# A mixture layer that gathers normalised rows, a residual added earlier, and norms begun per reload

## The edit

The score's rows `xn[:, 2]`, group by group, go to `tokens_d` in place of `R`; ScalarE waits for the store of one group before it writes the next. The gathered rows need no norm: the statistics, roots and scalings of the 8 experts are gone. Six experts are gathered in one run. The expert's result is one addition (product plus `b2`), without the input; the input (`R`) is added to `X` in the retention stage by eight additions `add_feat`. After the reload the additions to `X` are placed among the first norms of the attention, and TensorE and ScalarE wait for the first alone.

```diff
--- before.py
+++ after.py
@@ -489,8 +489,7 @@
             return [ap[:, P * j:P * (j + 1)] for j in range(4)]
 
 
-        LN_MOE = 0
-        LN_ATT = LN_MOE + NE
+        LN_ATT = 0
         LN_TOP = LN_ATT + NG
         NK = LAYERS * NG
         PERIODS = NK + 9
@@ -598,8 +597,10 @@
             load("moe_w1", moe_w1[:], w["L0_ffn_w1"].rearrange("e k n -> k e n"))
 
 
-            sp.wait_ge(normed, after(norm_list.index(("y", NG - 1))))
-            sp.dma_start(tokens_d.rearrange("(t p) d -> p t d", p=P), R[:]).then_inc(tokens_out, 16)
+            for g in range(NG):
+                sp.wait_ge(normed, after(norm_list.index(("score", g))))
+                sp.dma_start(tokens_d.rearrange("(g t p) d -> p g t d", g=NG, p=P)[:, g],
+                             xn[:, 2, :].rearrange("p (t d) -> p t d", t=4)).then_inc(tokens_out, 16)
 
 
             sp.wait_ge(key_ok, 3)
@@ -821,11 +822,11 @@
 
             inputs_in(pe, "rest")
             def moe_transposes(e):
-                pe.wait_ge(ln_out, after(LN_MOE + e))
+                pe.wait_ge(routed_in[e], 64)
                 if e:
                     pe.wait_ge(routed_T, e)
                 for j in range(4):
-                    t = nc.tensor.transpose(ps_t4[:, P * j:P * (j + 1)], xn[:, e % 2, P * j:P * (j + 1)], ident)
+                    t = nc.tensor.transpose(ps_t4[:, P * j:P * (j + 1)], routed[e][:, P * j:P * (j + 1)], ident)
                 t.then_inc(routed_t, 1)
 
             def moe_hidden(e):
@@ -847,7 +848,7 @@
                     moe_transposes(e + 2)
                 pe.wait_ge(moe_h_sb, 4 * e + 4)
                 if e:
-                    pe.wait_ge(moe_y_sb, e)
+                    pe.wait_ge(moe_out, e)
                 for j in range(4):
                     for f in range(FF):
                         m = nc.tensor.matmul(ps_y4[:, P * j:P * (j + 1)], hid[:, e % 2, f, P * j:P * (j + 1)],
@@ -855,7 +856,7 @@
                 m.then_inc(moe_y_ps, 1)
 
 
-            pe.wait_ge(moe_added, NB)
+            pe.wait_ge(moe_added, 1)
             def projections(g):
                 u = g % 2
                 if g + 1 < NG:
@@ -1023,6 +1024,8 @@
                 if kind in ("in", "ffn", "score"):
                     i = ("in", "ffn", "score").index(kind)
                     act.wait_ge((in_turn, ffn_turn, score_turn)[i], after(k - 1))
+                    if kind == "score" and k:
+                        act.wait_ge(tokens_out, 16 * k)
                     dst = xn[:, i, :].rearrange("p (t d) -> p t d", t=4)
                 else:
                     dst = rows_of(R, k)
@@ -1127,7 +1130,7 @@
 
 
             nc.scalar.preload_act_table(ACT.Silu)
-            act.wait_ge(moe_added, NB)
+            act.wait_ge(moe_added, 1)
             def copy_att(G, u):
                 act.wait_ge(t4_ps, after(G))
                 nc.scalar.activation(xT[:, u, :], ps_t4[:, :], ACT.Copy).then_inc(t4_sb, 1)
@@ -1353,6 +1356,11 @@
                 x = flat(rows_of(X, k))
                 nc.vector.tensor_tensor(x, x, flat(rows_of(R, k)), ALU.add).then_inc(fin_x, 1)
 
+            def add_feat(k):
+                dve.wait_ge(normed, after(norm_list.index(("y", k))))
+                x = flat(rows_of(X, k))
+                nc.vector.tensor_tensor(x, x, flat(rows_of(R, k)), ALU.add).then_inc(feat_added, 1)
+
             def keep_scores(k):
                 dve.wait_ge(score_ps, after(k - NG))
                 nc.vector.tensor_copy(
@@ -1386,6 +1394,8 @@
                             stats_of(*x, last=x == max(batch, key=lambda x: ("ffn", "in", "first", "y", "fin", "score").index(x[0])))
                     if dv == 5 and batch:
                         moments(p + 2)
+                    if dv == 6 and NG <= p - 7 < NK:
+                        add_feat(p - 7 - NG)
                     if T < HD * NK:
                         scan_state(T)
                     if dv == 7 and 0 <= p - 1 < NK:
@@ -1536,31 +1546,17 @@
             dve.wait_ge(slot_hot_used, after(NT - 1))
             nc.vector.tensor_scalar(routed_token[:], ps_fm[:, 0:NT], -1.0, None, ALU.add).then_inc(slots_ok, 1)
 
-            def routed_norm(e):
-                dve.wait_ge(routed_in[e], 64)
-                ln_begin(dve, quarters(routed[e]), LN_MOE + e, e % 2)
-                if e >= 2:
-                    dve.wait_ge(routed_t, e - 1)
-                ln_end(dve, quarters(routed[e]), quarters(xn[:, e % 2, :]), LN_MOE + e, e % 2)
-            for e in range(3):
-                routed_norm(e)
             for e in range(NE):
-                if e + 3 < NE:
-                    routed_norm(e + 3)
                 dve.wait_ge(moe_y_ps, e + 1)
-                nc.vector.tensor_tensor(routed[e], routed[e], ps_y4[:, :], ALU.add).then_inc(moe_y_sb, 1)
-                dve.wait_ge(moe_y_sb, e + 1)
-                r = routed[e].rearrange("p (t d) -> p t d", t=4)
-                nc.vector.tensor_tensor(r, r, moe_b2[:, e, :].unsqueeze(1).to_broadcast([P, 4, P]),
-                                        ALU.add).then_inc(moe_out, 1)
-            flat = "p t d -> p (t d)"
-            for b in range(NB):
+                nc.vector.tensor_tensor(routed[e].rearrange("p (t d) -> p t d", t=4), ps_y4[:, :].rearrange("p (t d) -> p t d", t=4),
+                                        moe_b2[:, e, :].unsqueeze(1).to_broadcast([P, 4, P]), ALU.add).then_inc(moe_out, 1)
+            def add_moe(b):
                 dve.wait_ge(moe_back[b], 16)
-                x, r = [m[:, TPS * b:TPS * (b + 1), :].rearrange(flat) for m in (X, R)]
+                x, r = [m[:, TPS * b:TPS * (b + 1), :].rearrange("p t d -> p (t d)") for m in (X, R)]
                 nc.vector.tensor_tensor(x, x, r, ALU.add).then_inc(moe_added, 1)
-
-
-            dve.wait_ge(moe_added, NB)
+                dve.wait_ge(moe_added, b + 1)
+
+
             def att_begin(h, u):
                 ln_begin(dve, x_tiles(h, u), 2 * h + (LN_ATT + u), u)
             def att_end(h, u):
@@ -1577,11 +1573,15 @@
                                                    rows512[:, u, :], gamma[:, j:j + 1], beta[:, j:j + 1],
                                                    ALU.mult, ALU.add)
                 last.then_inc(qk_ready, 1)
+            add_moe(0)
             att_begin(0, 0)
             att_begin(0, 1)
+            add_moe(1)
             att_end(0, 0)
             att_begin(1, 0)
             att_end(0, 1)
+            add_moe(2)
+            add_moe(3)
             with dve.Fori(0, NG // 2 - 2) as h:
                 for u in range(2):
                     att_end(h + 1, u)
@@ -1863,7 +1863,8 @@
 
 
             pool.wait_ge(slots_ok, 2)
-            pool.wait_ge(tokens_out, 16)
+            pool.wait_ge(tokens_out, 16 * NG)
+            pool.wait_ge(feat_added, NG)
 
             def gather_routed(e):
                 for j in range(4):
@@ -1871,15 +1872,9 @@
                         out=routed[e][:, P * j:P * (j + 1)], out_offset=None, in_=tokens_d,
                         in_offset=bass.IndirectOffsetOnAxis(ap=routed_token[:, 4 * e + j:4 * e + j + 1], axis=0)
                     ).then_inc(routed_in[e], 16)
-            for e in range(2):
+            for e in range(6):
                 gather_routed(e)
-            for e in range(3):
-                ln_root(pool, 4, LN_MOE + e, e % 2)
-                gather_routed(e + 2)
-            gather_routed(5)
             for e in range(NE):
-                if e + 3 < NE:
-                    ln_root(pool, 4, LN_MOE + e + 3, (e + 1) % 2)
                 if e + 6 < NE:
                     gather_routed(e + 6)
                 pool.wait_ge(moe_out, e + 1)
```

More of the change, by code:

```diff
@@ L391, in mega_kernel @@
         moe_y_ps = sem("moe_y_ps")
-        moe_y_sb = sem("moe_y_sb")
+        feat_added = sem("feat_added")
         moe_out = sem("moe_out")
```

## What the kernel has to compute

```python
feat = x.reshape(-1, D)                      # 4096 rows of 128
norm = layer_norm(feat, ln_g, ln_b)
scores = norm @ centroids.T
sort_by_expert = balanced_assignment(scores) # 512 rows for each of 8 experts
routed = feat[sort_by_expert].reshape(E, C, D)
h = layer_norm(routed, ln_g, ln_b)
h = gelu(einsum('ecd,edf->ecf', h, w1) + b1)
h = einsum('ecf,efd->ecd', h, w2) + b2
out = routed + h
return out.reshape(T, D)[inv].reshape(x.shape)
```

## The kernel as it stood

| what | value |
| --- | --- |
| time, median of 3 (lowest to highest) | 1231.22 us (1227.11 to 1231.69) |
| the profiled execution's own time | 1235.03 us |
| its span | 1233.3 us |
| mean granted TensorE clock | 0.82 |
| busy of the span: TensorE, VectorE, ScalarE, GpSimd | 59%, 67%, 43%, 52% |
| chain that ended last: GpSimd, issue, VectorE, TensorE, DMA | 33%, 21%, 19%, 14%, 5% |

### Profiler output for the unedited kernel

How to read it: one execution, slowest core, us unless ns; L and a number is a source line. 1 busy time by engine, 2 the same in 40 slices (tenths; PEclk the granted TensorE clock), 3 DMA queues, 4 the chain that set the end, 5 groups by cost and what they waited for, 6 DMA issues and landing times.

```text
span 1233.3 us, 16005 instructions
## 1 busy us (share of the span) xinstructions
PE 730.2 (59%) x3957; PEld 490.7 (40%) x3957; DVE 828.8 (67%) x2487; ACT 524.4 (43%) x1149; POOL 643.4 (52%) x668
## 2 busy tenths in 40 slices
PE   2558888887666400000547917677668558887871
PEld 1114443444344300000525615455434227777771
DVE  2799889888833338888822348899956785444445
ACT  3346766666356500000023304777735105454445
POOL 1799999999954200000067532344431016777771
PEclk9789999999978555555569969999979659999996
DMA  3866565454310250000051030000011001111117
GB/s 98 205 154 156 113 144 133 111 133 90 73 43 1 73 124 0 0 0 0 0 173 49 31 90 1 1 1 1 1 34 36 1 11 41 51 49 49 48 50 213
DMA packets 68171, 79.53 MB, mean 64 GB/s; under 512 B 7408, under 2 KB 42608, under 8 KB 68112
## 3 DMA queue, kind: packets, MB, share of 16 engines
q1 hardware_dynamic: 61456, 65.21, 21.6%
q0 software_dynamic: 6656, 13.64, 3.6%
HBM read 31.71 MB, written 13.57 MB: 37 GB/s over the span
## 4 chain that ended last, share of the span: by engine, by line
POOL 33%; issue 21%; DVE 19%; PE 14%; DMA 5%; ACT 5%; SPq 1%; DVEq 1%; POOLq 0%; ACTq 0%
POOL top_d L1927 5%; POOL x_rows L1917 5%; POOL decays L1818 4%; DVE hid L1610 4%; POOL arena L1818 3%; POOL arena L1809 3%; POOL norm_rs L1797 3%; POOL R L1822 3%; PE ps L922 3%; POOL R L1870 2%; POOL moe_d L1887 2%; DMA x_rows<-y_d,decays 1%; POOL rstd L479 1%; PE ps L818 1%; PE ps L709 1%
## 5 line engine op out<-in xcount | busy, mean ns | idle before, releaser
L1870 POOL DMA_INDIRECT R<-tokens_d,routed_token x32 | 31.1, 971 | 208.9 <-DVE routed_token L1537 200.0
L1917 POOL DMA_INDIRECT x_rows<-y_d,decays x72 | 77.7, 1079 | 83.0 <-DVE decays L1724 61.3
L1115 ACT ACTIVATE xT<-ps,vectors 128x512 f32<-128x512 f32 x8 | 6.2, 775 | 221.2 <-PE ps L828 221.2
L803 PE MATMUL ps<-digits,count 128*128 128x16 f16 x56 | 10.9, 195 | 141.9 <-DVE xT L1466 141.9
L1327 DVE TENSOR_TENSOR_SCAN decay_rows<-ps,decay_rows,arena 128x512 f32<-128x512 f32 x64 | 81.1, 1269 | 16.4 <-POOL arena L1809 15.1
L1030 ACT ACTIVATE xn<-R,norm_nb,norm_rs 128x128 f32<-128x128 f32 x160 | 64.8, 481 | 59.3 <-POOL norm_nb L1801 59.3
L1901 POOL TENSOR_TENSOR hid<-hid 128x512 f32<-128x512 f32 (+3 forms) x48 | 47.8, 997 | 78.0 <-DVE hid L1610 51.4
L1610 DVE RECIPROCAL hid<-hid 128x512 f32<-128x512 f32 (+3 forms) x32 | 83.1, 2619 | 7.5 <-ACT hid L1165 7.2
L1327 DVE TENSOR_TENSOR_SCAN decay_rows<-ps,arena 128x512 f32<-128x512 f32 x64 | 77.3, 1208 | 13.8 <-POOL arena L1809 13.8
L1927 POOL DMA_INDIRECT top_d<-x_rows,decays x72 | 71.4, 991 | 28.6 <-issue 18.6
L1215 ACT ACTIVATE hid<-ps,k_slots 128x128 f32<-128x128 f32 x288 | 81.7, 373 | 2.7 <-PE ps L980 2.7
(11 more groups left out here) (267 smaller groups left out, 2077.5 us busy)
## 6 DMA issues: line engine op xcount, KB each, us to landing
moe_w<-v_sb SPq DMA_DIRECT2D x128, 256.0 KB, 4.9
X<-in_L_attn_x_dram SPq DMA_DIRECT2D x4, 512.0 KB, 6.3
moe_w<-in_L_ffn_w_dram SPq DMA_DIRECT2D x8, 256.0 KB, 4.9
moe_w<-in_L_ffn_w_dram SPq DMA_DIRECT2D x1, 2048.0 KB, 10.5
tokens_d<-R SPq DMA_DIRECT2D x1, 2048.0 KB, 9.1
decay_rows<-in_L_ffn_W_dram SPq DMA_DIRECT2D x1, 2048.0 KB, 10.2
R<-moe_d SPq DMA_DIRECT2D x4, 512.0 KB, 6.1
y_d<-xn SPq DMA_DIRECT2D x8, 256.0 KB, 2.3
```

The source lines that it names most:

```text
L1870: nc.gpsimd.indirect_dma_start(out=routed[e][:, P * j:P * (j + 1)], out_offset=None, in_=tokens_d, in_offset=bass.IndirectOffsetOnAxis(ap= ...
L1917: nc.gpsimd.indirect_dma_start(out=block_x[:, b % 4, :], out_offset=None, in_=y_d, in_offset=bass.IndirectOffsetOnAxis(ap=token_of[:, b:b ...
```

## Measured

Change in run time: -1.7%.

The changed kernel takes 1209.23 us (median of 4 runs, 1208.75 to 1211.78) against 1231.45 us for the kernel before: a ratio of 0.983, with a 95% interval of 0.981 to 0.986, or 22.2 us less.

A forecast was written before the change was run, and what follows sets the result against it. The prediction took GpSimd to bound the first mixture before and TensorE after the change; 1231.2 - 14.5 (expert stage) - 3 (norms after reload) + 2.5 (retention stage) = 1216 us, range 1209 to 1223 us.

The forecast's parts named there:

- GpSimd as what sets the pace before: First mixture, kernel before: GpSimd's 32 gathers and 32 scatters, 0.97 us plus 0.30 us of issue each, take about 81 us.
- wait in turn: First mixture, kernel before: VectorE, TensorE and GpSimd wait for one another within a stage of 103.5 us; waits not sized.
- TensorE as the tighter one after the change: First mixture, changed kernel: GpSimd alone would end near 699 us, but TensorE makes the last scatter end near 707 us.
- TensorE's time for an expert: First mixture, changed kernel: 3.8 + 3.6 us and 0.7 us of transposes, 8.1 us per expert, 65 us for eight.
- the first gather's rows: First mixture, changed kernel: the first gather still lands at 628.9 us.
- The 7 us charged for the low clock and the first gelu: First mixture, TensorE: some 7 us extra because the first expert runs at the low clock and waits for the gelu.
- The norms that begin per reload: After the reload: norms begin behind the first addition instead of the fourth, 5.3 us earlier; 3 us kept as gain.
- The cost in the retention stage: Retention stage: added additions and waiting of the last score for stores landing 2.3 us after issue, charged at 2.5 us.
- the eight additions at 0.7 us each: Retention stage: eight additions of about 0.7 us each run mostly beside GpSimd's roots.
- The strongest way to the other side: Retention stage: tail scores wait out stores (7 x 2.3 us), additions lie bare (8 x 0.7 us): 1236 us; slower given 0.02.
- the 14.5 us charged: First mixture's expert stage: the last scatter ends 14 to 15 us earlier, entered in the sum as 14.5 us gained.

## Review

### Why the prediction came out as it did

The forecast was 1216 us with 1209 to 1223 us as the range; 1209.23 us lies at its lower edge. The direction was right, and the gain was 22.2 us where 15 us were forecast.

**The main cause.** The gain comes from the expert stage of the first mixture (first gather to last scatter), which went from 103.5 to 83.5 us. In the kernel before, GpSimd takes the roots of the experts' norms in one order with the gathers and scatters: ahead of the sixth expert's scaled rows stand 40 issues of 1.26 us and six roots of 1.3 us, and TensorE gets these rows 61.9 us after the first gather, against 46.6 us in the changed kernel. That is 15.3 of the 20.0 us; the other 4.7 us lie behind these rows. With the norms put back into the changed kernel, on rows that are already normalised, it took 1227.26 us, 18.0 us more. With the same norms but their root as a small VectorE instruction, and none on GpSimd, it took 1213.16 us: 14.1 of these 18.0 us hang on GpSimd's roots, not on the statistics and scalings. How much of the 14.1 us is the roots' own time (10.4 us of GpSimd) and how much their late place in its order was not separated. The Trainium skill, "PSUM — Partial Sum Buffer", section "Engine vs sequencer instructions", says that GpSimd's queue is strictly first in, first out; the trace agrees. In the kernel before, the sixth expert's statistics were ready at 671.2 us (VectorE, 670.81 + 0.38), and its root began at 677.49 us, right behind the last of four scatters (676.50 + 0.97 = 677.47 us).

**GpSimd as what sets the pace before, 81 us of issues.** Right: with TensorE's share cut down the stage took 80.8 us. But the prediction said only that the engines "wait in turn" before and gave the waits no size. They were 12.2 us, and 3.3 us in the changed kernel. With the norms put back, moving VectorE's addition ahead of its scaling brought no gain (1227.01 against 1227.26 us): GpSimd's waits for results went from 8.1 to 6.0 us, and TensorE got the sixth expert's rows at the same 62.3 us. This points to TensorE's late rows, and not VectorE's order, as what kept GpSimd idle.

**TensorE as the tighter one after the change.** The engine was right, the size was not. The chain of waits of the changed kernel runs through TensorE from 628.23 to 690.24 us, and a delay of its first rows by 3.3 us (the norms put back with their root on VectorE) made the stage 3.3 us longer. But the prediction let TensorE end the stage 8 us later than GpSimd alone would (707 against 699 us), and it was 2.7 us: with TensorE's second product halved the stage fell from 83.5 to 80.8 us, and the kernel took 1208.16 us, 1.1 us less. The mis-sized term is TensorE's time for an expert. The prediction added three durations to 8.1 us and put the last product near 701 us and the last scatter near 707 us. Measured, an expert takes 7.45 us, since the rows overlap and two of those used (3.81 and 0.66 us against 3.74 and 0.60 us) came from a stretch where TensorE had just waited; the last product ended at 694.9 us and the last scatter at 701.1 us. Of the 6 us, 5.2 are the pace (8 x 0.65 us) and 0.7 the first gather's rows, in at 628.2 us and not at 628.9 us. The 7 us charged for the low clock and the first gelu came out as a total: 694.9 - 628.2 = 66.7 us, 7.1 us over 8 x 7.45. The prediction did not work them out, and they also hold 0.88 us of waiting for VectorE before the last product, so this is in part luck. The clock granted was 0.59 of full speed on average in the first 22 us, and 1.00 from 640 to 690 us.

**The norms that begin per reload, 3 us.** Right: with all four additions put back ahead of the norms the kernel took 1212.71 us, so this part is worth 3.5 us.

**The cost in the retention stage, 2.5 us.** Its size stays open. In the two traces the last copy of scores came 0.67 us later; by difference (next paragraph) the cost is 1.3 us. The prediction took the eight additions at 0.7 us each beside GpSimd's roots. Seven did that (0.66 us), but the first took 4.08 us in the changed kernel, and TensorE then stood idle for 4.29 us where it had stood for 0.78 us. The last store took 2.27 us and let ScalarE wait for 0.42 us, but in two other profiled executions with the same retention stage it took 3.81 and 4.47 us and the wait was 1.96 and 2.61 us. The strongest way to the other side, every score waiting out a store, did not come true: ScalarE began the two scores before the last 6.5 and 6.2 us after the one ahead of each, longer than a scaling (1.63 us) and a store together.

**The sum.** The stage gives 20.0 us by the traces and the reload 3.5 us by its run, together 23.5 us for 22.2 measured. The difference, 1.3 us, is what is left for the cost of the retention stage, with all errors in it: the first gather began between 616.2 and 622.8 us in the profiled executions, a spread larger than that. Against the forecast the stage gave 5.5 us more than the 14.5 us charged, the reload 0.5 us more, and the retention stage cost about 1 us less.

### What to carry to other kernels

An engine that takes its work in one order can cost twice: by its own time, and by when it gets to small results that another engine waits for. Before sizing a removed step, follow one late item (here the sixth expert's rows) through that engine's order and count what stands ahead. And take an engine's pace from start to start of the same row in an undisturbed stretch, since a sum of TensorE's durations counts overlaps twice (7.94 against 7.45 us).

### What the runs showed of the hardware

- A small tensor operation on GpSimd is dear beside the same size on VectorE: in the expert stage before, the power over 128x4 values took 1.03 to 1.05 us, with a first addition of 0.20 to 0.22 us, where VectorE's multiply and add over 128x4 took 0.17 to 0.40 us. These are different operations; the root itself was not run on VectorE.
- GpSimd's indirect transfers kept one rhythm in this stage: 0.94 us + 0.30 us for a gather and 0.97 us + 0.30 us for a scatter, with VectorE nearly idle (5.53 of 83.5 us busy) as with the norms put back (0.95 and 0.97 us). The first after a root or a pause took 1.0 to 1.2 us, and single ones up to 1.44 us.
- The same VectorE addition of 128x512 values took 0.66 us seven times and 4.08 us once in one execution; the long one was the first in all six profiled executions, 1.57 to 4.10 us. The cause is open.
